# Summing the second half's expert rows into their own residual rows, and splitting the constant loads at the start of attention

## The diff under test

In the second attention the order of tiles becomes: the four tiles of batch g, then the four of batch 8+g, in the same `sequence`. The latter are added straight into `part` (which holds the residual by then), `output` adds attention's result on top, and `part` is stored to `out` itself: those tiles have no load of `total` and no store from it. Every `sequence` of the second attention holds eight tile sums now; before, the first held four, the rest eight, and four stood behind the last output. In both attentions the identity, the tokens and seven constants are loaded first, the five other weights after the first keys; VectorE clears stack 0 before it waits for constants, and stack 1 after the second rotation.

```diff
-NCONST = 14
+NCONST = 8
+NLATER = 5
@@ order of the tiles
-        summed = [(TB * g + q, None) for g in range(1) for q in range(TB)]
-        for g in range(1, BH):
-            summed += [(TB * g + q, None) for q in range(TB)] + [(TB * (BH + g - 1) + q, g - 1) for q in range(TB)]
-        summed += [(TB * (B - 1) + q, BH - 1) for q in range(TB)]
+        summed = []
+        for g in range(BH):
+            summed += [(TB * g + q, False) for q in range(TB)] + [(TB * (BH + g) + q, True) for q in range(TB)]
+        stored = [sum(1 for k in range(r, n, RG) if not summed[k][1]) for n in range(NT + 1) for r in [n % RG]]
+        res_v = part_v if half == 0 else out[b0:b0 + BH].rearrange("b (t p) n -> b p t n", p=P)
@@ block.sync
+            loads = [(r1[:].rearrange("p (i n) -> p i n", i=4), A.masks), (wq[:], by_k(A.WqT)), (cos[:], A.cos), (sin[:], A.sin),
+                     (hmask[:], A.hmask), (force[:], A.force), (edge[:], A.edge)]
+            later = [(wv, A.WvT), (wsg, A.sgT), (wsu, A.suT), (wo, A.WoT), (wsd, A.sdT)]
...
-                sp.dma_start(part_v[bass.ds(b, 1)].rearrange("o p t n -> p (o t) n"), part[:]).then_inc(s_ps, 16)
+                sp.dma_start(res_v[bass.ds(b, 1)].rearrange("o p t n -> p (o t) n"), part[:]).then_inc(s_ps, 16)
...
-            sp.wait_ge(s_zr, 2)
-            sp.dma_start(zrow_d, qst[1][80:82].bitcast(F32)).then_inc(s_zd, 16)
-            sp.wait_ge(s_zd, 16)
+            sp.dma_start(identf[:], A.ident).then_inc(s_c, 16)
             tokens_in(0)
+            sp.dma_start(th[64:82, :], A.krows).then_inc(s_kr, 16)
+            for dst, src in loads:
+                sp.dma_start(dst, src).then_inc(s_c, 16)
             keys_in(0, 0, 0)
+            for dst, src in later:
+                sp.dma_start(dst[:], by_k(src)).then_inc(s_c2, 16)
+            sp.wait_ge(s_zr, 1)
+            sp.dma_start(zrow_d, qst[0][80:82].bitcast(F32)).then_inc(s_zd, 16)
             keys_in(0, 1, 1)
             split_out(0, 0)
+            sp.wait_ge(s_zd, 16)
             queries_in(0, 0)
             selection_in(0, 0, 0)
             split_out(1, 1)
+            sp.wait_ge(s_zr, 2)
             queries_in(1, 1)
@@ block.gpsimd
+                    if summed[n - RG][1]:
+                        pool.wait_ge(s_ad, n - RG + 1)
+                    else:
+                        pool.wait_ge(s_ob[r], 16 * stored[n])
...
-                if j is not None:
-                    pool.wait_ge(s_ps, 16 * j + 16)
-                pool.dma_start(total[:, r, :], part_t[t]).then_inc(s_tl[r], 16)
+                if not own:
+                    pool.dma_start(total[:, r, :], part_t[t]).then_inc(s_tl[r], 16)
...
             def store(n):
-                pool.wait_ge(s_ad, n + 1)
-                pool.dma_start(out_t[summed[n][0]], total[:, n % RG, :]).then_inc(s_ob[n % RG], 16)
+                if not summed[n][1]:
+                    pool.wait_ge(s_ad, n + 1)
+                    pool.dma_start(out_t[summed[n][0]], total[:, n % RG, :]).then_inc(s_ob[n % RG], 16)
@@ block.tensor: the wait for the cast masks moves from the start to just before the first sequence
+            pe.wait_ge(s_cv, 1)
+            pe.wait_ge(s_c2, 16 * NLATER)
             sequence(0, True, False)
@@ block.vector
+            def clear_stack(c):
...
+            nc.vector.memset(vsb[:, :, :, HD:HD + 1], 1.0)
+            nc.vector.memset(vsb[:, :, :, HD + 1:32], 0.0)
+            clear_stack(0)
+            dve.wait_ge(s_c, 16 * NCONST)
...
-                    if i in (5, 15) and half == 1 and (b > 0 or c == 0):
-                        add_rows()
+                    if i in (5, 15) and half == 1:
+                        add_rows(b)
...
+                if half == 1:
+                    dve.wait_ge(s_ad, 2 * TB * (b + 1))
                 dve.wait_ge(s_bR, bb.count(f"y{v}", b))
...
+                if own:
+                    target = part[:, t % TB, :]
+                    dve.wait_ge(s_xr, 16 * b + 16)
...
             rotate(0, 1)
+            clear_stack(1)
             from_zero(0)
...
             for v in range(2):
                 output(BH - 1, v)
-            if half == 1:
-                for q in range(TB):
-                    add_rows()
```

More of the change, by code:

```diff
@@ L804, in attention @@
         s_c = sem("a_consts_loaded")
+        s_c2 = sem("a_later_consts_loaded")
+        s_kr = sem("key_rows_loaded")
         s_cv = sem("a_consts_ready")
@@ L821, in attention @@
         s_zd = sem("zero_rows_stored")
+        s_kz = sem("key_rows_spread")
         s_kb = sem("k1_spread")
@@ L881, in _ @@
         def _(sp):
[L882 to L888, removed]
+            by_k = lambda src: src.rearrange("(k p) n -> p k n", p=P)
+            loads = [(r1[:].rearrange("p (i n) -> p i n", i=4), A.masks), (wq[:], by_k(A.WqT)), (cos[:], A.cos), (sin[:], A.sin),
+                     (hmask[:], A.hmask), (force[:], A.force), (edge[:], A.edge)]
+            later = [(wv, A.WvT), (wsg, A.sgT), (wsu, A.suT), (wo, A.WoT), (wsd, A.sdT)]
+            assert len(loads) + 1 == NCONST and len(later) == NLATER
             def tokens_in(b):
@@ L1012, in gather @@
             def gather(n):
-                t, j = summed[n]
+                t, own = summed[n]
                 r, u = n % RG, n // RG
                 if u > 0:
-                    pool.wait_ge(s_ob[r], 16 * u)
+                    if summed[n - RG][1]:
+                        pool.wait_ge(s_ad, n - RG + 1)
+                    else:
+                        pool.wait_ge(s_ob[r], 16 * stored[n])
+                    pool.sem_inc(s_pass_s, 1)
                 nc.gpsimd.tensor_copy(gidx[:, r, :], K.slots[:, t, :]).then_inc(s_gi, 1)
-                if j is not None:
-                    pool.wait_ge(s_ps, 16 * j + 16)
-                pool.dma_start(total[:, r, :], part_t[t]).then_inc(s_tl[r], 16)
+                if not own:
+                    pool.dma_start(total[:, r, :], part_t[t]).then_inc(s_tl[r], 16)
                 pool.wait_ge(s_gi, n + 1)
@@ L1037, in combine_all @@
                 for r in range(RG):
-                    pool.wait_ge(s_ob[r], 16 * len(range(r, NT, RG)))
+                    pool.wait_ge(s_ob[r], 16 * sum(1 for k in range(r, NT, RG) if not summed[k][1]))
             if half == 0:
@@ L1047, in _ @@
             pe.wait_ge(s_c, 16 * NCONST)
-            pe.wait_ge(s_cv, 1)
             def fill(name, b):
@@ L1106, in attend @@
                 beside(-1)
+                if isinstance(u, int) and u < 2:
+                    pe.wait_ge(s_kz, HU * (c + 1))
                 pe.wait_ge(s_st[c], 144 * b + 144)
@@ L1284, in gate @@
             def gate(b, i):
+                if isinstance(b, int) and b == 0 and i == 0:
+                    act.wait_ge(s_kz, 2 * HU)
                 o, _ = filled(f"G{i}", b)
@@ L1383, in _ @@
             nc.vector.memset(zeros, 0.0).then_inc(s_z, 1)
-            dve.wait_ge(s_c, 16 * NCONST)
-            for c in range(2):
+            def clear_stack(c):
                 nc.vector.memset(qst[c][64:P].bitcast(F32), 0.0)
@@ L1388, in _ @@
                 dve.wait_ge(s_zr, c + 1)
+                dve.wait_ge(s_kr, 16)
                 for h in range(HU):
-                    nc.vector.tensor_copy(kst[c][64:82, h, :], th[64:82, :])
+                    nc.vector.tensor_copy(kst[c][64:82, h, :], th[64:82, :]).then_inc(s_kz, 1)
             nc.vector.memset(vsb[:, :, :, HD:HD + 1], 1.0)
             nc.vector.memset(vsb[:, :, :, HD + 1:32], 0.0)
+            clear_stack(0)
+            dve.wait_ge(s_c, 16 * NCONST)
             nc.vector.tensor_copy(cb[:].rearrange("p i n -> p (i n)"), r1[:]).then_inc(s_cv, 1)
@@ L1527, in attend @@
                 for g in range(2):
-                    if half == 1 and (b > 0 or c == 0):
-                        add_rows()
+                    if half == 1:
+                        add_rows(b)
                     dve.wait_ge(s_bR, bb.count(f"o{g}_{c}", b))
@@ L1544, in _, with add_rows @@
             done = [0]
-            def add_rows():
+            def add_rows(b):
                 n = done[0]
                 done[0] += 1
-                t, r, u = summed[n][0], n % RG, n // RG
-                dve.wait_ge(s_tl[r], 16 * u + 16)
+                t, own = summed[n]
+                r, u = n % RG, n // RG
+                if own:
+                    target = part[:, t % TB, :]
+                    dve.wait_ge(s_xr, 16 * b + 16)
+                else:
+                    target = total[:, r, :]
+                    dve.wait_ge(s_tl[r], 16 * stored[n] + 16)
                 dve.wait_ge(s_gt[r], 16 * TOPK * (u + 1))
                 for k in range(TOPK):
-                    ins = nc.vector.scalar_tensor_tensor(total[:, r, :], yk[:, r, k, :], K.weights[:, t, k:k + 1], total[:, r, :],
-                                                         ALU.mult, ALU.add)
+                    ins = nc.vector.scalar_tensor_tensor(target, yk[:, r, k, :], K.weights[:, t, k:k + 1], target, ALU.mult, ALU.add)
```

## The computation

```python
xn = _layernorm(x)
# attention, per batch, 16 heads of width 16
q, k = _rope(q, k)
k1 = k.reshape(b, H, n1, G * D) @ k_lod1.T          # one summary key per 32 keys
top1 = top_k(q . k1, 8)                             # blocks of 32 keys to attend to
attend = (chosen blocks | last 128 keys) & causal
attn_out = softmax(where(attend, q . k * SCALE, -inf)) @ v @ W_o.T
# mixture of experts, 8192 tokens, 32 experts, 6 chosen per token
routed[token] = sum over the 6 chosen e of  w[token, e] * expert_e(xn[token])
shared = (silu(xn @ shared_gate.T) * (xn @ shared_up.T)) @ shared_down.T
return x + attn_out + routed + shared
```

## Where the time went without the edit

| What | Value |
|---|---|
| Time, median of 3 runs (lowest to highest) | 3117.84 us (3105.41 to 3121.31) |
| The profiled execution's own time, its span | 3116.99 us, 3115.3 us |
| Busy share of the span: TensorE, VectorE, ScalarE, GpSimd | 76%, 57%, 31%, 37% |
| First load of the first attention issued, first score matmul (L1128) | 410.56 us, 485.83 us |
| First `cos` load of the second attention issued, first score matmul (L1128) | 2059.77 us, 2133.39 us |

### Profiler output for the unedited kernel

How to read it: one execution, slowest core, us unless ns; L and a number is a source line. 1 busy time by engine, 2 the same in 40 slices (tenths; PEclk the granted TensorE clock), 3 DMA queues, 4 the chain that set the end, 5 groups by cost and what they waited for, 6 DMA issues and landing times. The chain is left out here.

```text
span 3115.3 us, 52004 instructions
## 1 busy us (share of the span) xinstructions
PE 2355.8 (76%) x15937; PEld 1776.5 (57%) x15938; DVE 1760.7 (57%) x5929; ACT 968.1 (31%) x2190; POOL 1157.7 (37%) x1448
## 2 busy tenths in 40 slices
PE   2677617787877887849999999946878778778781
PEld 1445504555555655528999999934545545545551
DVE  5666655655555556514553333337676776676772
ACT  1111104343343433412333333313334334334330
POOL 0000056666666400004443333332155454454463
PEclk9677658889889988979999999977989889888886
DMA  4122257656666653345555555556557656656632
GB/s 138 61 82 81 88 137 177 180 148 164 179 152 165 145 75 55 59 172 184 169 171 169 169 171 169 171 141 122 103 123 151 133 127 144 134 128 143 125 113 64
DMA packets 281375, 419.41 MB, mean 135 GB/s; under 512 B 38586, under 2 KB 198211, under 8 KB 280428
## 3 DMA queue, kind: packets, MB, share of 16 engines
q1 hardware_dynamic: 177358, 222.98, 31.7%
q0 software_dynamic: 46896, 128.00, 14.3%
q10 hardware_dynamic: 57010, 67.19, 6.1%
HBM read 242.59 MB, written 176.62 MB: 135 GB/s over the span
## 5 line engine op out<-in xcount | busy, mean ns | idle before, releaser
L648 POOL COPY wtile<-w_gate_up 128x512 f32 x416 | 256.2, 645 | 728.1 <-PE psG L616 385.5
L1517 DVE TENSOR_REDUCE m_h<-psS_h 128x1 f32<-128x512 f32 (+2 forms) x768 | 351.5, 503 | 262.0 <-PE psS_h L1133 261.0
L1152 PE MATMUL psS_h<-qst_h,kst_h 128*128 128x512 f32 (+3 forms) x1024 | 396.7, 446 | 107.0 <-DMA qst_h<-mT_h 95.4
L1128 PE MATMUL psS_h<-kst_h,qst_h 128*128 128x512 f32 (+3 forms) x1024 | 397.8, 437 | 79.0 <-DVE m_h L1517 64.7
L989 POOL DMA_INDIRECT xs_d<-xns_h,idx_h x384 | 380.7, 991 | 206.3 <-issue 112.2
L1023 POOL DMA_INDIRECT yk_h<-y_d,gidx_h x384 | 381.4, 993 | 122.5 <-issue 122.5
L616 PE MATMUL psG<-xT,wtile 128*128 128x128 f32 x3328 | 407.5, 276 | 0.0
L616 PEld LDWEIGHTS psG<-xT,wtile 128*128 128x128 f32 x3328 | 389.7, 193 | 0.5 <-DVE xT L684 0.4
L1330 ACT ACTIVATE p0T_h<-psS_h 128x512 f32<-128x512 f32 x256 | 145.4, 600 | 699.6 <-PE psS_h L1157 696.5
L1152 PEld LDWEIGHTS psS_h<-qst_h,kst_h 128*128 128x128 f32 x1024 | 219.7, 218 | 126.0 <-DMA qst_h<-mT_h 66.6
L1128 PEld LDWEIGHTS psS_h<-kst_h,qst_h 128*128 128x128 f32 x1024 | 208.4, 205 | 110.2 <-DVE m_h L1517 61.3
(11 more groups left out here) (177 smaller groups left out, 3976.7 us busy)
## 6 DMA issues: line engine op xcount, KB each, us to landing
xrow<-xs_d SPq DMA_DIRECT2D x208, 256.0 KB, 2.6
y_d<-yrow ACTq DMA_DIRECT2D x208, 256.0 KB, 2.1
kst_h<-k_split SPq DMA_DIRECT2D x128, 256.0 KB
qst_h<-q_split SPq DMA_DIRECT2D x128, 256.0 KB
k_split<-ksp SPq DMA_DIRECT2D x64, 256.0 KB, 2.6
q_split<-split_h SPq DMA_DIRECT2D x64, 256.0 KB, 2.3
xin<-in_x SPq DMA_DIRECT2D x16, 512.0 KB, 6.2
xn_d<-xnorm SPq DMA_DIRECT2D x16, 512.0 KB, 4.1
```

The lines of the kernel that those rows point to most:

```text
L648: nc.gpsimd.tensor_copy(wtile[:, j, i], w_all[:, :, bass.ds(cols["v"][2 * j + i], 2 * I)]).then_inc(s_wt[i], 1)
L1128: nc.tensor.matmul(psS[:, j, at:at + n], qst[c][:, h, P * t:P * t + P], kst[c][:, h, 0:n], start=True, stop=False)
L1152: nc.tensor.matmul(psS[:, j, at:at + n], kst[c][:, h, P * t:P * t + P], qst[c][:, h, P * t:S], start=True, stop=False)
L1517: ins = nc.vector.tensor_reduce(m[:, heads[0], t:t + 1], psS[:, j, at:at + n], AX.X, ALU.max)
```

## Forecast, written ahead of the run

The prediction took each of the three changed places to be bounded by a chain, not a busy engine. It summed 3117.8 - 51 (end) - 48 (two starts) + 6 (added sums) = 3025 us, between 3003 and 3050 in 8 of 10 cases.

## Measured

New time over old: 0.9709, so faster.

The changed kernel took 3025.3 us, median of four runs (3019.4 to 3028.2), against 3116.9 us: a ratio of 0.9709, with a 95% interval from 0.9679 to 0.9739. Run again beside other kernels it took 3034.1 us (3022.1 to 3038.2), against 3117.1 us there: 0.9724 (0.9696 to 0.9753). So the gain is 83 to 92 us.

A forecast was written before the change was run, and what follows sets the result against it.

The forecast's parts named there:

- The end loses 51 us: After attention's last output: with its store as the program's last, closing as the old one did, the end comes 51 us earlier.
- the 5.9 us of the old last store: At the program's end: the new last store closes as the old one did, 5.9 us after being issued.
- Each start loses 24 us: Start of both attentions: tokens and needed constants come first, stack 0 is cleared beside them; 24 us less for each start.
- the rotation, said to begin 32 us earlier: Attention starts: tokens and needed constants land within 10 us of the first issue, so the first rotation begins some 32 us earlier.
- the clear of the second stack stays on the path: Attention starts: clearing stack 1 still costs 11.5 us between the second rotation and the first maximum, partly idle time before.
- ScalarE's wait for the padding writes allows about the same gain: First attention's start: ScalarE also waits for padding writes, last issued at 455.1 us; this allows about the same 24 us gain.
- The four more sums of the first batch show by half, 6 us: Second attention's first sequence: four more sums of 3.1 us each, about half showing, adding 6 us.
- The strongest way to a slower kernel: Second attention's sums wait for gathers and the sync queue holds back the stacks at the starts: about 3200 us.
- Sums waiting for their gathers inside the batches: Second attention: own-batch sums wait for gathers as the tail's did, 32 times some 4 us on VectorE, 128 us in all.
- The sync queue holding back the stacks: Attention starts: keys ahead in the sync queue hold back the stacks, so the starts bring nothing instead of 48 us.

## Afterwards

### Why the prediction was right, and where its terms were off

The main cause of the gain is the end of the kernel. Before, the last four tiles of expert rows were gathered, summed and stored after attention was done, and 57.9 us passed from the last output's addition to the end; now 4.1 us do. The sums could move because there was room: VectorE takes 11 us more in the batches of the second attention, and its waits for gathered rows went from 38.6 us to none. With the new sums alone, and the old starts, the kernel took 3066.1 us against 3115.1. The rest comes from the two starts of attention: with them alone it took 3074.2 us.

The steps of the prediction, in italics, and what was measured:

- *The end loses 51 us.* It lost 53.8. The mechanism was as said; the size was 3 us off because the new last store closes faster. The prediction gave it the 5.9 us of the old last store, 128 KB issued by GpSimd. The store that is last now, 512 KB issued by the sync engine, closed after 3.4 us (3014.45 to 3017.8); in the kernel before, the stores of this size from `part` had taken a median of 3.5 us from issue to landing.
- *Each start loses 24 us.* Counted from the first load to the first maximum, the first lost 21.8 us (76.3 to 54.5) and the second 20.7 us (75.5 to 54.9): 42 us where 48 were forecast. The step that was mis-sized is the rotation, said to begin 32 us earlier; it began 29 us earlier, since TensorE could begin its transposes only 11.8 and 10.7 us after the first load, when the last needed constant was there and not within the 10 us counted on, and ScalarE's first copy then waited for the cast of the masks, which stands behind the clear of stack 0: it came 1.9 and 2.9 us after the transposes began instead of 1.2. That the clear of the second stack stays on the path was right in the first start, where VectorE goes from it to the first maximum without a wait. In the second start it is done at 2092.4 us, and the first maximum waits until 2094.1 for the first score.
- *ScalarE's wait for the padding writes allows about the same gain.* It held: ScalarE was released at 466.65 us and TensorE's first score came at 468.8, while VectorE was busy with the clear until 472.7 us anyway.
- *The four more sums of the first batch show by half, 6 us.* That batch grew by 6.4 us in the profile of the changed kernel, and by 5 to 9 us in the others that have these sums; the four sums are 12 us of VectorE's work.
- *The strongest way to a slower kernel* that the prediction named had two parts. Sums waiting for their gathers inside the batches did not occur at all. The sync queue holding back the stacks did occur in the second start: 16.1 us passed from the store of the rotated queries (2062.06) to the loads that wait for it (2078.12), where it was 7.5 us before (2110.79 to 2118.33), at a DMA busy share of the start of 0.90 instead of 0.68. The keys and the five later weights stand ahead of that store in the same queue. With both clears put back behind the constants the same loads stand ahead of it too, but the store comes later: the DMA engines had moved almost nothing (1 GB/s) for the 9.4 us before it, and the same passage took 2.8 us. The Trainium skill, "DMA: Bandwidth & Descriptors", section "Two DMAs through the same engine are not ordered", states that within one queue of one DMA engine descriptors start in order; the trace agrees with that by these 16.1 and 2.8 us, though no run moves the store alone, and in the first start the passage hardly grew (8.3 to 8.7 us).
- What this delay cost in the second start is 1.1 us, because the clear of the second stack hid the rest. ScalarE had the selection rows ready at 2073.7 us, their store was issued at 2080.23, after the delayed loads, and their load at 2089.46; the first score, which by the program waits for them and not for the second stack, came at 2093.1. VectorE had finished the clear 0.6 us before. In the four other profiles with these starts VectorE waited 0 to 2.7 us for the first score, most with the saved transfers put back, where the clear ended 2.2 us before that score. So in the second start a shorter clear alone would not bring the first score earlier; the queue would have to be relieved too.
- *What the order of loads and the place of the clears each gave* the prediction did not separate. With both clears behind the constants the starts took 66.1 and 63.6 us, against 50.0 and 53.9 us in the changed kernel and 75.3 and 74.5 before. So loading tokens first gave about 9 and 11 us, and moving the clears, on top of that, about 16 and 10. No run moves the clears alone.

The sum of 3025 us met the first median to a third of a microsecond, and that is luck: the same program gave 3034.1 us in the second set, and its errors partly cancelled, 3 us too little at the end against 6 us too much at the two starts. The terms added up to 93 us; measured in the first profile they make 54 + 42 - 6 = 90, and the runs show 83 to 92.

### What to carry to other kernels

Look at what stands alone behind the last output. In this kernel work that VectorE had room for earlier cost its whole length there, and only a part of itself where it went: four sums behind the end cost 54 us, of which 38.6 us were waits for gathered rows, and 5 to 9 us inside a batch. At the start of a stage, follow each wait of every engine to the last instruction before it: moving the tokens forward gave 20 of the 46 us by which the two starts shrank, because a copy on ScalarE waited for a cast that stood behind VectorE's clears. And look for the wait that ends just before the one you remove: in the second start the clear hid a delay of the sync queue.

### What the runs showed that was not expected

The same program can differ by 13.5 us in one stretch between executions: the seven later batches took 792.9 us at a granted clock of 0.89 and 806.4 us at 0.88, with TensorE busy 625.0 and 631.1 us for the same 4241 matmuls. No run separates the execution from the chip here, but four executions of this program on one chip also spread over 16 us. The front stage, which no run changed, ended at 410.6 us in the profile of the kernel before, at 418.7 us in that of the changed kernel, and between 405.4 and 419.5 us in the others. So a difference of 10 us between single profiles of this kernel says nothing until the same program has been profiled twice.

The 8.4 MB of loads and stores that the change saves could be put back without a visible price: 3034.9 us with all of them, in another set of runs, 3032.5 us with the loads alone, and 3034.1 us without beside these.
